# One-hots for picked rows: one comparison out of PSUM, a pick ahead, and products in two or three bursts

### What is the reference?

```python
h = max(layernorm(x), 0); x = x + L0(h, src, dst)      # and so for L1, L2, L3, each on the x so far
# L0: p = h*mask @ W.T; s = leaky_relu(p @ attn)[src]; a = exp(s - segment_max(s, dst)[dst]) / denom[dst]
#     relu(segment_sum(p[src] * a, dst))
# L1: the same with 3 heads, edge features (16 wide), self loops, two more linear layers, a layernorm
# L2: agg = segment_sum(h[src] * dis[src] * dis[dst], dst) with self loops; 8 products of agg with 128x128,
#     each relu and weighted by a softmax coefficient, summed
# L3: 8 heads of 16: a = exp(leaky_relu(s_src[src] + s_tgt[dst]) - max) / denom; elu(segment_sum(p[src]*a, dst) + x @ W_skip)
```

### Which lines change?

VectorE's 25 comparisons of a pick become one operation over 25 x 128 elements. Its row of source numbers no longer comes by a DMA that copies it to all 128 partitions: the DMA brings it to one partition, and TensorE spreads it into PSUM by a product with ones (`spread_row`). The comparison is made one pick ahead of the products that use it. The products of a pick run in three bursts of 9, 9 and 7 in three hands (layers 0 and 3) or two of 13 and 12 (layer 2), and begin in the hand in which the next pick is compared. In layer 0 `spread_tops` moves from PSUM bank 7 to bank 6, and `shift` writes `shifted` first. The diff, cut:

```diff
-            PICK_HANDS = HANDS // PN // 2 * 2 if PN else 0
+            PICK_HANDS = HANDS // PN if PN else 0
+            PICK_BURSTS = min(PICK_HANDS, 3)
...
-                pick_src = [scan_tmp[:, q * PN * P:(q + 1) * PN * P] for q in range(2)]
+                pick_src = [a_edge[:].rearrange("p c h -> p (c h)")[0:1, q * PN * P:(q + 1) * PN * P] for q in range(2)]
...
+                spread_src = ps[:, 7 if L == 0 else 6, 0:P]
...
-                        sp.dma_start(pick_src[q], rows.rearrange("s e -> (s e)").unsqueeze(0).broadcast_to([P, PN * P])).then_inc(src_in[q], 16)
+                        sp.dma_start(pick_src[q], rows.rearrange("s e -> (s e)").unsqueeze(0)).then_inc(src_in[q], 16)
...
-                                    sp.wait_ge(pick_hot, (u * 2 + q + 1) * PN)
+                                    sp.wait_ge(pick_row, (u * 2 + q + 1) * PN)
...
+                    def pick_hots_of(i, q, k):
+
+                        dve.wait_ge(pick_row, i * PN + (k + 1))
+                        if k or not isinstance(i, int):
+                            dve.wait_ge(picked, i * PN + (k + 1))
+                        row = spread_src.unsqueeze(1).broadcast_to([P, NB, P])
+                        dve.tensor_tensor(pick_hots[(q * PN + k) % 2], row, node_no[:].unsqueeze(2).broadcast_to([P, NB, P]), ALU.is_equal).then_inc(pick_hot, 1)
...
-                    def pick_hots_of(i, q, k):
-
-                        if k == 0:
-                            dve.wait_ge(src_in[q], (i + 2 - q) * 8)
-                        dve.wait_ge(picked, i * PN + (k - 1 + 2))
-                        for b in range(NB):
-                            last = dve.tensor_scalar(pick_hots[(q * PN + k) % 2][:, b, :], pick_src[q][:, k * P:(k + 1) * P], node_no[:, b:b + 1], None, ALU.is_equal)
-                        last.then_inc(pick_hot, 1)
...
                             if PN and not isinstance(i, int) and h % PICK_HANDS == 0 and h // PICK_HANDS < PN:
-                                pick_hots_of(i, q, h // PICK_HANDS)
+                                if h // PICK_HANDS + 1 < PN:
+                                    pick_hots_of(i, q, h // PICK_HANDS + 1)
+                                else:
+                                    pick_hots_of(i + 1, 1 - q, 0)
...
-                            if PN and not isinstance(i, int) and h >= 3 and (h - 3) % PICK_HANDS == 0 and (h - 3) // PICK_HANDS < PN:
-                                keep_pick(i, q, (h - 3) // PICK_HANDS)
+                            if PN and not isinstance(i, int):
+                                for k in range(PN):
+                                    if h == min(k * PICK_HANDS + PICK_BURSTS, HANDS - 1):
+                                        keep_pick(i, q, k)
...
+                    def spread_row(i, q, k):
+
+                        if k == 0:
+                            pe.wait_ge(src_in[q], (i + 2 - q) * 8)
+                        if k or not isinstance(i, int):
+                            pe.wait_ge(pick_hot, i * PN + k)
+                        pe.matmul(spread_src, ones[0:1, :], pick_src[q][0:1, k * P:(k + 1) * P], start=True, stop=True).then_inc(pick_row, 1)
+
+                    def spread_next(i, q, h):
+
+                        k = h // PICK_HANDS
+                        if L == 3 and h >= 4:
+                            pe.wait_ge(dst_read, i + 2)
+                        if k + 1 < PN:
+                            spread_row(i, q, k + 1)
+                        else:
+                            spread_row(i + 1, 1 - q, 0)
+
                     def pick(i, q, h):
 
-                        k, piece = divmod(h - 1, PICK_HANDS)
-                        if k >= PN or piece >= 2:
+                        k, burst = divmod(h, PICK_HANDS)
+                        if k >= PN or burst >= PICK_BURSTS:
                             return
-                        if piece == 0:
+                        if burst == 0:
                             if k == 0:
                                 pe.wait_ge(part_cut, cuts)
-                            pe.wait_ge(pick_hot, i * PN + (k + 1))
                             pe.wait_ge(pick_kept, i * PN + (k + 1 + 2 * PN - len(set(pick_banks))))
-                        for b in range(13 * piece, min(13 * piece + 13, NB)):
+                        n = -(-NB // PICK_BURSTS)
+                        for b in range(burst * n, min(burst * n + n, NB)):
                             mm = pe.matmul(ps[:, pick_banks[(q * PN + k) % 2], 0:3 * width], pick_hots[(q * PN + k) % 2][:, b, :],
                                            triple[:, b, :, :].rearrange("p j w -> p (j w)"), start=(b == 0), stop=(b == NB - 1))
-                        if piece:
+                        if burst == PICK_BURSTS - 1:
                             mm.then_inc(picked, 1)
 
                     def body(i, q, last):
                         for h in range(HANDS):
+                            picks = PN and not isinstance(i, int)
+                            if picks and h % PICK_HANDS == 0 and h // PICK_HANDS < PN:
+                                spread_next(i, q, h)
                             pe.wait_ge(hot_ready, i * HANDS + h + 1)
...
-                            if PN and h and not isinstance(i, int):
+                            if picks:
                                 pick(i, q, h)
...
+                    if PN:
+                        spread_row(0, 0, 0)
```

More of the change, by code:

```diff
@@ L314, in row_pass @@
                 pick_hot, picked, pick_kept = sem(f"L{L}_pick_hot"), sem(f"L{L}_picked"), sem(f"L{L}_pick_kept")
+                pick_row = sem(f"L{L}_pick_row")
                 rest = hs[:] if L == 2 else tab3 if L == 3 else tab[:, :, 0:width]
@@ L327, in landed @@
                 return (i - q) * (8 * (HAND - made)) + 16 * HAND
+            spread_tops = ps[:, 6, 256:288] if L == 0 else ps[:, 7, 0:32]
             def turned_scores(k):
@@ L389, in load_src, with end_src @@
                         rows = src_rows[first:first + PN, :] if isinstance(first, int) else src_rows[bass.ds(first, PN), :]
-                        sp.dma_start(pick_src[q], rows.rearrange("s e -> (s e)").unsqueeze(0).broadcast_to([P, PN * P])).then_inc(src_in[q], 16)
+                        sp.dma_start(pick_src[q], rows.rearrange("s e -> (s e)").unsqueeze(0)).then_inc(src_in[q], 16)
+                    def end_src():
+                        for q in range(2):
+                            sp.wait_ge(src_in[q], 16 * (BODIES // 2 - q))
                     if PN:
@@ L398, in _ @@
                                 for q in range(2):
-                                    sp.wait_ge(pick_hot, (u * 2 + q + 1) * PN)
+                                    sp.wait_ge(pick_row, (u * 2 + q + 1) * PN)
                                     load_src(u * 2 + q + 4, q)
-                            for q in range(2):
-                                sp.wait_ge(src_in[q], 16 * (BODIES // 2 - 1))
+                            sp.wait_ge(pick_row, (BODIES - 3) * PN)
+                            load_src(BODIES - 1, 0)
+                            end_src()
                         return
@@ L445, in serve @@
                         if PN and more:
-                            sp.wait_ge(pick_hot, (i + 1) * PN)
-                            load_src(i + 4, q)
+                            sp.wait_ge(pick_row, (i + 1) * PN)
+                            load_src(min(i + 4, BODIES - 1) if isinstance(i, int) else i + 4, q)
                     if L == 3:
@@ L454, in _ @@
                     for q in range(2):
-                        serve(BODIES - 4 + q, q, False)
+                        serve(BODIES - 4 + q, q, q == 0)
                     if L == 0:
@@ L703, in shift @@
                         got = ps[:, 6, 0:K * BODY].rearrange("p (k s) -> p s k", k=K)
+                        if L == 0:
+                            dve.tensor_tensor(shifted[:, :, 0:1], topped[:, :, 0:1], got, ALU.subtract).then_inc(shifted_ready, 1)
                         dve.tensor_copy(edge_cols[:, 0, 0:K], got[:, 0, :])
@@ L708, in shift @@
                         if L == 0:
-                            dve.tensor_tensor(shifted[:, :, 0:1], topped[:, :, 0:1], got, ALU.subtract).then_inc(shifted_ready, 1)
                             return
@@ L720, in exponent @@
                         dve.wait_ge(turned, i * TURNS + 5)
-                        dve.tensor_scalar(first_hot[:], ps[:, 7, K:K + 1], iota_p[:, 0:1], None, ALU.is_equal)
-                        tie(i, dve.tensor_tensor(rescale[:, 0, 0:K], last_max[:, 0:K], ps[:, 7, 0:K], ALU.subtract))
+                        dve.tensor_scalar(first_hot[:], spread_tops[:, K:K + 1], iota_p[:, 0:1], None, ALU.is_equal)
+                        tie(i, dve.tensor_tensor(rescale[:, 0, 0:K], last_max[:, 0:K], spread_tops[:, 0:K], ALU.subtract))
                         dve.tensor_scalar(rescale[:, 0, 0:K], rescale[:, 0, 0:K], 0.0, None, ALU.min).then_inc(exponent_ready, 1)
```

(8 more changed lines are left out.)

### What did one profiled run look like?

One profiled execution on the slowest core, in us unless ns is written; L12 is line 12 of the kernel. 1 busy time (PEld: TensorE's weight loads), 2 busy tenths in 40 slices (PEclk: granted clock), 3 DMA queues, 4 the chain that ended last, 5 costly groups with the idle time before them and its releaser, 6 DMA issues. The chain is left out here.

```text
span 4770.2 us, 79607 instructions
## 1 busy us (share of the span) xinstructions
PE 2848.2 (60%) x14428; PEld 1928.9 (40%) x14429; DVE 3164.5 (66%) x13336; ACT 1476.6 (31%) x4390; POOL 3107.0 (65%) x3189
## 2 busy tenths in 40 slices
PE   6355555555367777777726666666573556555555
PEld 6234443434233333344424444444432344444444
DVE  3466666666466666666767777777555677677777
ACT  1244454545256666666720000000041111111112
POOL 4577777773477777777227777777607766666662
PEclk7577777777588888888958887888685777677676
DMA  6334434444333333333212222222303323323322
GB/s 141 89 109 108 110 108 108 109 108 90 67 81 82 79 75 80 81 81 90 19 35 58 57 59 57 57 57 57 45 21 90 78 72 77 78 68 77 77 68 44
DMA packets 176699, 363.63 MB, mean 76 GB/s; under 512 B 59703, under 2 KB 96575, under 8 KB 175947
## 3 DMA queue, kind: packets, MB, share of 16 engines
q0 software_dynamic: 102016, 214.32, 21.2%
q1 hardware_dynamic: 74314, 146.06, 9.7%
HBM read 321.03 MB, written 39.92 MB: 76 GB/s over the span
## 5 line engine op out<-in xcount | busy, mean ns | idle before, releaser
L377 POOL DMA_INDIRECT gath<-table,idx_ring x1452 | 1421.3, 979 | 577.5 <-issue 412.8
L377 POOL DMA_INDIRECT A<-table,idx_ring x1452 | 1405.1, 968 | 483.4 <-issue 401.8
L951 PE MATMUL ps<-weighted,onehot 128*128 128x133 f32 (+2 forms) x4160 | 918.9, 375 | 698.0 <-DVE A L819 391.9
L819 DVE TENSOR_TENSOR A<-A,ps 128x133 f32 (+3 forms) x1664 | 594.8, 357 | 914.7 <-PE ps L951 391.2
L951 PEld LDWEIGHTS ps<-weighted,onehot 128*128 128x128 f32 x4160 | 696.3, 230 | 849.3 <-issue 716.3
L634 DVE TENSOR_SCALAR onehot<-iota_row,dst_step 128x128 f32<-128x128 f32 x2932 | 655.7, 294 | 7.7 <-DVE last_max L724 3.7
L928 PE MATMUL ps<-A 128*128 128x384 bf16 (+1 forms) x3000 | 652.7, 377 | 0.0
L603 DVE TENSOR_SCALAR A<-scan_tmp,node_no 128x128 bf16<-128x128 f32 x3000 | 608.8, 296 | 58.9 <-issue 58.9
L557 ACT COPY weighted<-weights 128x20 f32<-128x20 f32 (+2 forms) x520 | 109.2, 210 | 1118.5 <-PE ps L951 1107.2
L253 POOL DMA_INDIRECT gath<-table,idx_step x128 | 135.5, 1058 | 471.0 <-DMA table<-hs 168.8
L928 PEld LDWEIGHTS ps<-A 128*128 128x128 bf16 x3000 | 336.8, 112 | 254.5 <-issue 117.4
(11 more groups left out here) (394 smaller groups left out, 3471.7 us busy)
## 6 DMA issues: line engine op xcount, KB each, us to landing
A<-hot_rows SPq DMA_DIRECT2D x52, 512.0 KB
dst_hi<-hot_rows SPq DMA_DIRECT2D x52, 512.0 KB
gath<-table,idx_ring POOLq DMA_INDIRECT x1452
A<-table,idx_ring POOLq DMA_INDIRECT x1452
A<-dst_rows SPq DMA_DIRECT2D x26, 512.0 KB, 5.6
dst_hi<-dst_rows SPq DMA_DIRECT2D x26, 512.0 KB
hot_rows<-A SPq DMA_DIRECT2D x26, 512.0 KB, 3.1
hot_rows<-dst_hi SPq DMA_DIRECT2D x26, 512.0 KB
```

The costliest lines, as they stand in the source:

```text
L377: pool.indirect_dma_start(ring[q][:, s, 0:width], None, table, bass.IndirectOffsetOnAxis(ap=idx_ring[:, q, s:s + 1], axis=0)).then_inc(row ...
L819: dve.tensor_tensor(a, a, ps[:, (h % DEPTH) * GPH + g, 0:W], ALU.add).then_inc(flushed, 1)
L951: mm = pe.matmul(ps[:, (h % DEPTH) * GPH + j // GROUP, 0:W], hots[s], rhs, start=(j % GROUP == 0), stop=(j % GROUP == GROUP - 1))
```

### How long did it take before?

| | before |
|---|---|
| time, median of 3 | 4766.43 us (4766.25 to 4771.4) |
| profiled execution | 4772.03 us; its span 4770.2 us |
| VectorE (DVE) busy | 3164.5 us (66%) |
| GpSimd (POOL) busy | 3107.0 us (65%) |
| TensorE (PE) busy | 2848.2 us (60%) |
| ScalarE (ACT) busy | 1476.6 us (31%) |
| comparisons for picks | 4200 |
| granted TensorE clock, mean | 0.762 |

### What did the forecast say?

The prediction took GpSimd (POOL) and its waits to bound the picking layers: 35 us from layer 0, 5 from layer 2 and 95 from layer 3 sum to 135 us saved, so 4631 us, range 4550 to 4710.

### Did it help?

Faster: a run takes 3.8% less time than it did.

The changed kernel took 4587.74 us (median of 4 runs, 4580.62 to 4600.46) against 4768.64 us before: a ratio of 0.9623, interval 0.9599 to 0.9648, 181 us less. The forecast was 4631 us.

What follows compares the result with a forecast made beforehand.

Steps and rivals of the forecast that it cites:

- GpSimd's pace as the bound: Picking layers: gathers set the pace; waits for other engines allow at most 47 us in layer 0, 140 in layer 3.
- Layer 0 was forecast at 35 us: Layer 0: 35 us saved of the at most 47 us that GpSimd lost to ScalarE's weighted rows over 24 bodies.
- The length of the comparison: VectorE, each pick: one operation over 3,200 elements out of PSUM takes 3.5 us for 5.1, saving 1.6 us.
- The way to a slower kernel that the forecast called the strongest: Broadcast operands, one in PSUM: comparison at half rate, about 7 us, layers 2 and 3 VectorE-bound, near 4960 us; slower 0.09.
- The product that spreads the row: TensorE's added small product for the row and VectorE's wait for it: put inside the slack, at no cost.
- Layer 2: 5 us forecast: Layer 2: already at GpSimd's pace, 36.3 us of gathers a body, so a faster VectorE gains only 5 us.
- Layer 3: the term that was mis-sized: Layer 3: 95 us saved, 75 from shorter comparisons over 24 bodies and 20 from comparisons overlapping products.
- the overlap of comparison and products: Layer 3: with the comparison made one pick ahead, it and the products run together, giving another 20 us.

### Why was the prediction right on the mechanism and short in layer 3?

The main cause of the 181 us: the changed kernel no longer makes GpSimd's stream of gathers (its indirect DMAs of 128 rows each) wait. Beyond the usual 0.30 us of issue between two gathers, GpSimd lost 123 us to other engines in layer 3 and 32 in layer 0 before, and 2.9 and 5.1 after; a layer's fetch stretch, from its first gather to its last, fell by 130 of 1136 us in layer 3 and by 35 of 951 in layer 0. Two parts did it together. With the single comparison out of PSUM alone, in the old order, the kernel took 4679.2 us, ratio 0.983; with the new order alone and the 25 old comparisons 4734.7 us, ratio 0.994; with both 4587.7, ratio 0.962. And both need the row in PSUM: with the row in SBUF and all else as changed, the kernel took 5039.0 us, ratio 1.059.

**GpSimd's pace as the bound: right, with some luck in the sizes.** The forecast read the possible gain of a layer from GpSimd's waits: at most 47 us in layer 0 and 140 in layer 3, next to nothing in layer 2. What was reached is 35, 130 and 11 us. With one more pick (128 rows made by products with one-hots in place of a gather) and so one gather fewer in each body of 32 steps, layer 2 fell by 31 us although VectorE and TensorE had more to do. But not all of the gain is waits. The forecast put nothing on the gathers themselves, and they got shorter: from 0.972 to 0.962 us in layer 0, 0.971 to 0.957 in layer 2, 0.989 to 0.975 in layer 3, 29 us in all. In each of these layers all four kernels with the row in PSUM lie below both kernels with the 25 comparisons. Layer 0 was forecast at 35 us, without a reason for 35 out of 47, and its 35 are 27 of waits and 7 of shorter gathers: that it came out exactly is luck.

**The length of the comparison: right.** It was estimated at 3.5 us from two reductions out of PSUM, 550 ns for 384 elements and 957 ns for 768, and took 3.49 us. The way to a slower kernel that the forecast called the strongest, the operation at half that rate, did not happen (its price, near 4960 us, was not worked out).

**The product that spreads the row: inside the slack, as forecast.** VectorE's comparison waits 48 us for it in 850 us of layer 3, 2.2 us a body, and TensorE waits 119 us before it; GpSimd, which sets the pace, lost only 2.9 us over the whole layer.

**Layer 2: 5 us forecast, 11 measured.** Nearly all of it is the gather itself, 0.971 us before and 0.957 after: 0.0145 us over 760 gathers is 11 us. Before, gathers that overlapped the 25 short comparisons took 0.983 us and the others 0.961; after, 0.955 and 0.958.

**Layer 3: the term that was mis-sized.** It was put at 95 us, 75 for VectorE's 1.6 us a pick and 20 for the overlap of comparison and products, and it was 130. The split was wrong too. The comparison alone gave 40 us, not 75, and the order on top of it gave 90, not 20. In the old order TensorE stands idle for much of the time in which VectorE compares: in 3650 to 4500 us TensorE was busy in 24% of the comparisons' time before and in 35% with the shorter comparison. So of the 3.1 us that the shorter comparison spared a body, 1.1 returned in the wait of VectorE's sums (the flush) for TensorE's products, which went from 4.0 to 5.1 us a body. With the comparison one pick ahead TensorE has products to make while VectorE compares: it was busy in over 99% of that time, and the wait of the flush fell to 2.3 us. Part of what it fell by stands now before the comparison, which waits 2.2 us a body for its row; the waits of VectorE for TensorE (flush, comparison and the running maximum) are 6.5 us a body before, 8.1 with the shorter comparison in the old order and 4.5 after. The order alone gave 58 us, and the two together 130, more than the 98 of their sum. Nothing in the sum of durations shows that; the wait of the flush for TensorE's products, 75.8 us in 850 us of layer 3 before, points to it, and the forecast did not use it. That the bursts are three and shorter is not part of it: with two bursts layer 3 took 1003 us against 1006.

**The order is no gain by itself everywhere.** In layer 2 the order alone cost 37 us, because a comparison made one pick ahead waits for the burst that frees its buffer. With 25 comparisons VectorE waited 57 us for that in 700 us of layer 2, and GpSimd 50 us for VectorE's sums; with the single comparison VectorE waits 33 us for TensorE before it and GpSimd 5.5. That the shorter comparison leaves slack for this wait is argued from these waits, not tested by itself.

**A rival that was left out.** The forecast costed the new operation by its length alone. Whether its row lies in SBUF or PSUM changes its length by nothing (3.485 and 3.488 us) and the kernel by 451 us: a gather that starts while a comparison with two SBUF inputs runs does not end before it, 3.66 us for 0.95. The exceptions, 10 of 348 in two kernels, began in the comparison's first 0.04 us. The forecast of a faster kernel held because the change happens to put the row into PSUM, and in this it was lucky. The Trainium skill's page "SBUF — State Buffer", section "Who interferes with whom", says that a VectorE instruction with two SBUF inputs contends with a GpSimd instruction that reads SBUF, and one with at most one SBUF input, outside VectorE's two-port modes, does not. The traces agree: overlapped gathers mean 2.49 us in the first case and 0.955 in the second, in layer 2. The same section of the Trainium skill reports a two-input VectorE operation that did not stall a DMA and infers that the making of a DMA's descriptors is spared by it; it does not speak of indirect DMAs. Those here, which read their row numbers out of SBUF, are not spared, and the measurement decides.

Of the 46 us between the 135 forecast and the 181 measured, layer 3 makes 35 and layer 2 6; 20 lie outside the layers' fetch stretches, 5 go off again in layer 1, and 10 are the difference between the two profiled executions, 191 us, and the medians.

What stays open: the 20 us outside the fetch stretches, and which step of a gather is held up. It is one at its start, since a held gather ends 0.82 us after the comparison, out of 0.95. In the pair with the row in SBUF and in PSUM the row's place was changed together with what brings it, a DMA to 128 partitions for a DMA to one and a product. The DMA is not the cause by itself: the kernel before and the one in which its 25 comparisons alone became one operation bring the row by the same DMA, and overlapped gathers of layer 2 mean 0.983 us in the first and 2.49 in the second.

### What carries over to other kernels?

Where GpSimd issues indirect DMAs without a pause, choose the operands of VectorE's long operations by where they lie: one input out of PSUM cost nothing in length here and kept the gathers at 0.95 us; two inputs in SBUF made the kernel 451 us longer. Read the possible gain from the waits of the engine that sets the pace, and ask of an operation that gets shorter which engine it was holding up: if its neighbour stands idle during it, part of the gain can return as a wait, here 1.1 of 3.1 us a body, until the two are made to overlap. A reordering and a shortening can be worth more together than their sum, so test each alone before you keep or drop one.

### What the hardware did that was not expected

- A VectorE operation of 3.48 us with two SBUF inputs held an indirect DMA of GpSimd that began during it until past its end: 3.66 and 3.98 us for 0.95. In two kernels 336 of the 348 gathers that began during one ended 0.81 to 0.83 us after it, and two later; the other 10 began in its first 0.04 us and took 0.94 us, and so did those that began shortly before it. The same operation with one input in PSUM left it at 0.94 to 0.95 us.
- The 25 short comparisons with a per-partition scalar, one SBUF tensor each, held up gathers only a little: 1.017 us overlapped against 0.981 in layer 3.
- An element-wise operation over 3,200 elements whose two inputs are both broadcast ran at 1.09 ns an element, 3.49 us, out of SBUF as out of PSUM.
